# The scan of a Mamba-like block in two pairs of batches, and another order of each engine's work per batch

### What does this kernel compute?

```python
xz = jnp.einsum('bld,ed->ble', xn, W_in)            # 4 x 1024 x 128 in, 256 + 256 out
x_part, z = jnp.split(xz, 2, axis=-1)
x_conv = jax.nn.silu(_causal_depthwise_conv(x_part, conv_w, conv_b))    # 4 taps
def step(state, inp):                               # 16 states, 1024 steps, each batch alone
    u_t, xc_t, z_t = inp
    state = state @ A.T + u_t @ Bm.T
    out = (xc_t + state @ Cm) * jax.nn.sigmoid(z_t)
    return (state, out)
x = x + ga * (y @ W_out.T + h)     # then norm, router, top-k and experts on the result
```

### What was edited?

Every step of the scan now handles a pair of batches. Pair 0 (batches 0 and 1) has its seven products between batch 2's projections. Pair 1 has its first product between batch 3's gate projections and the other six in the first four output turns; those turns then use a single bank for their projections, since pair 1's products use the other. Powers of A are formed a batch earlier, batch 3's gate projections come before the output turns, holding the gates and scaling w_out move behind the moments of batches 2 and 3, GpSimd's first two base sums come earlier, and ScalarE reads a batch's gates behind its other work. The widths of the other products and copies change from four batches to two in the same way as the ones shown.

```diff
-        sc_bank, out_bank, tr3_bank, router_bank = bank[2:6], bank[6:8], bank[0], bank[1]
+        sc_bank, tr3_bank, router_bank = bank[2:6], bank[0], bank[1]
+        out_bank = [bank[6]] * HALF + [bank[7], bank[6]] * (HALF // 2)
...
+                pool.wait_ge(xn_ready, n + 1)
...
+            pool.wait_ge(gates_ready, 1)
+            base(0)
+            base(1)
...
-            pool.wait_ge(xn_ready, 2 * B)
-            pool.wait_ge(gates_ready, 1)
-            pool.wait_ge(state_ready, 1)
-            base(0)
-            base(1)
...
             for b in range(B):
                 for m in range(M):
                     conv_start(b, m)
-                    if b in (1, 2):
-                        power_step(b, m)
-                    if b + 2 < B:
-                        first_norm(b + 2, m)
+                    if b < 2:
+                        power_step(b + 1, m)
                 if b + 1 < B:
                     second_norm(b + 1)
-                    gate_part(b, 0)
-                    if b >= 1:
-                        power_step(b, 2)
+                if b < 2:
+                    power_step(b + 1, 2)
+                    first_norm(b + 2, 0)
+                if b + 1 < B:
                     transposed(b + 1)
-                    gate_part(b, 1)
-                    if b == 2:
-                        act.wait_ge(pow_mm, 12)
-                        act.activation(last_pad[:, :, PAD:], small_bank[:, 0:2 * (P + S)].rearrange(
-                            "p (r t) -> p r t", r=2), ACT.Copy).then_inc(pow_ready, 1)
+                if b == 1:
+                    act.wait_ge(pow_mm, 12)
+                    act.activation(last_pad[:, :, PAD:], small_bank[:, 0:2 * (P + S)].rearrange(
+                        "p (r t) -> p r t", r=2), ACT.Copy).then_inc(pow_ready, 1)
+                if b < 2:
+                    first_norm(b + 2, 1)
+                for m in range(M):
+                    gate_part(b, m)
 
             seed(0)
             seed(1)
-            gate_part(B - 1, 0)
...
             for n in range(1, UNITS + 4):
                 if n + 1 < UNITS:
                     seed(n + 1)
-                if n == 1:
-                    gate_part(B - 1, 1)
                 if 0 <= n - 2 < UNITS - 1:
                     third_norm(n - 2)
                 if 0 <= n - 3 < UNITS - 1:
...
+            def scan_product(p, k):
+
+                pair = slice(PAIR * p, PAIR * (p + 1))
+                pe.wait_ge(scan_step, 7 * p + k + 1)
...
-                        ins = pe.matmul(small_bank[:, 0:B * 16], last_pad[:, 0, PAD - S * i:PAD - S * i + P],
-                                        y1v[:, :, :, i], start=(i == 0), stop=(i == STEPS - 1))
+                        ins = pe.matmul(small_bank[:, 0:PAIR * 16], last_pad[:, 0, PAD - S * i:PAD - S * i + P],
+                                        y1v[:, pair, :, i], start=(i == 0), stop=(i == STEPS - 1))
...
-            rows_over(0)
-            for b in range(B):
-                x_part(b, 0)
-                if b in (1, 2):
-                    power_product(b, 0)
+            def scan_rows(b):
 
                 if b == 0:
                     pe.wait_ge(pow_ready, 6)
...
                                     xn_t[:, b % 2, i, :], start=(i == 0), stop=(i == STEPS - 1))
                 ins.then_inc(scan_in, 1)
 
+            rows_over(0)
+            for b in range(B):
+                if b == 2:
+                    scan_product(0, 0)
+                x_part(b, 0)
+                if b < 2:
+                    power_product(b + 1, 0)
+                elif b == 2:
+                    scan_product(0, 1)
                 x_part(b, 1)
-                if b in (1, 2):
-                    power_product(b, 1)
+                if b < 2:
+                    power_product(b + 1, 1)
+                elif b == 2:
+                    scan_product(0, 2)
+                    scan_product(0, 3)
+                scan_rows(b)
+                if b < 2:
+                    power_product(b + 1, 2)
+                elif b == 2:
+                    scan_product(0, 4)
                 if b + 1 < B:
-                    z_part(b, 0)
-                    if b >= 1:
-                        power_product(b, 2)
                     rows_over(b + 1)
-                    z_part(b, 1)
-                if b == 2:
+                if b == 1:
                     pe.wait_ge(pow_ready, 12)
                     pe.wait_ge(const_ready, 7)
                     for r in (1, 2):
                         ins = pe.matmul(small_bank[:, (r - 1) * (P + S):r * (P + S)], select_last[:, :],
                                         powers[:, r, :], start=True, stop=True)
                     ins.then_inc(pow_mm, 1)
-            for k in range(7):
-                scan_product(k)
+                elif b == 2:
+                    scan_product(0, 5)
+                z_part(b, 0)
+                if b == 2:
+                    scan_product(0, 6)
+                elif b == B - 1:
+                    scan_product(1, 0)
+                z_part(b, 1)
...
             def states_out(n):
 
                 b, hf = n // 2, n % 2
-                if n == 0:
-                    pe.wait_ge(state_ready, 1)
+                if n % (2 * PAIR) == 0:
+                    pe.wait_ge(state_ready, n // (2 * PAIR) + 1)
...
                 b = k1 // 2
                 pe.wait_ge(y_ready, 2 * (k1 + 1))
                 pe.wait_ge(wout_ready, B)
-                if k1 >= 2:
+                if 1 <= k1 < HALF:
+                    pe.wait_ge(x1_ready, k1)
+                elif k1 > HALF:
                     pe.wait_ge(x1_ready, k1 - 1)
                 for k in range(HALF):
                     for m in range(M):
-                        ins = pe.matmul(out_bank[k1 % 2][:, k * D:(k + 1) * D],
+                        ins = pe.matmul(out_bank[k1][:, k * D:(k + 1) * D],
                                         y_pair[:, k1 % 2, k // 2, m, (k % 2) * CH:(k % 2 + 1) * CH],
                                         wout_g[:, b, m, :], start=(m == 0), stop=(m == M - 1))
...
             for n in range(UNITS + 4):
                 if n < UNITS:
                     states_out(n)
-                if n < M:
-                    z_part(B - 1, n)
+                if n < HALF:
+                    scan_product(1, (1, 2, 4, 5)[n])
                 if 1 <= n <= UNITS:
                     project(n - 1)
+                if n == 1:
+                    scan_product(1, 3)
                 if 0 <= n - 3 < UNITS:
                     normalised(n - 3)
+                if n == HALF - 1:
+                    scan_product(1, 6)
                 if n >= 4:
                     router(n - 4)
             pe.wait_ge(in_r2, 32)
...
+            def second_moments(b):
+
+                order.after(tile_moments(1, lambda j: hs[:, b, j, :], st2, b))
+                mean_variance(1, st2, b)
+            def columns(t, p):
+                return t[:, PAIR * p:PAIR * (p + 1), :].rearrange("p b C -> p (b C)")
+
+            def scan_at(p, k):
+                dve.wait_ge(scan_mm, 7 * p + k)
+
+            def first_states(p):
+                dve.wait_ge(scan_in, PAIR * (p + 1))
+                dve.tensor_copy(columns(y1, p), y_bank[:, PAIR * p * CH:PAIR * (p + 1) * CH]).then_inc(scan_step, 1)
+
+            def second_states(p):
+                scan_at(p, 1)
+                dve.tensor_copy(columns(y2, p), small_bank[:, 0:16 * PAIR]).then_inc(scan_step, 1)
+
...
+            def first_carried(p):
+                scan_at(p, 7)
+                dve.tensor_tensor(columns(y1, p), columns(y1, p), small_bank[:, 0:PAIR * CH], ALU.add
+                                  ).then_inc(state_ready, 1)
+
+            second_moments(0)
+            first_moments(2)
+            mean_variance(0, st1, 2)
+            first_moments(3)
+            mean_variance(0, st1, 3)
+            second_moments(1)
+            conv_taps(0, 0)
+            conv_taps(0, 1)
+            second_moments(2)
+            hold_gate(0, gate_a_parts)
+            conv_taps(1, 0)
+            conv_taps(1, 1)
+            first_states(0)
+            second_moments(3)
+            second_states(0)
             for b in range(B):
...
+                gated_w_out(b)
+            conv_tap(2, 0, 1)
+            third_states(0)
+            third_carried(0)
+            conv_tap(2, 0, 2)
+            second_carries(0)
+            conv_tap(2, 0, 3)
+            second_carried(0)
+            conv_tap(2, 1, 1)
+            first_carries(0)
+            conv_tap(2, 1, 2)
+            first_carried(0)
+            conv_tap(2, 1, 3)
+            conv_taps(3, 0)
+            first_states(1)
+            conv_taps(3, 1)
+            second_states(1)
...
+                if n == 0:
+                    third_states(1)
+                elif n == 1:
+                    third_carried(1)
+                elif n == 2:
+                    second_carried(1)
+                elif n == 3:
```

(64 more changed lines are left out.)

### What does the profiler show before the change?

One profiled execution on the slowest core, in us unless ns is written; L12 is line 12 of the kernel. 1 busy time (PEld: TensorE's weight loads), 2 busy tenths in 40 slices (PEclk: granted clock), 3 DMA queues, 4 the chain that ended last, 5 costly groups with the idle time before them and its releaser, 6 DMA issues.

```text
span 209.6 us, 4048 instructions
## 1 busy us (share of the span) xinstructions
PE 163.4 (78%) x1430; PEld 118.8 (57%) x1430; DVE 138.1 (66%) x434; ACT 108.8 (52%) x238; POOL 95.0 (45%) x106
## 2 busy tenths in 40 slices
PE   0857691997796996799999997630489599999994
PEld 0532450562453476456987784200249498999994
DVE  3599899939859046752899996768695653332162
ACT  2377859478939531025378998821333355542100
POOL 4584999036420300080499996000577854424200
PEclk9995597699999997559999999996557999999999
DMA  5978800000000000000012111200014456400073
GB/s 152 367 195 248 257 6 0 0 3 0 2 0 0 3 0 0 0 2 3 0 50 92 65 50 68 86 0 0 21 46 151 135 148 181 131 0 3 3 267 136
DMA packets 12195, 15.04 MB, mean 72 GB/s; under 512 B 2192, under 2 KB 9104, under 8 KB 12176
## 3 DMA queue, kind: packets, MB, share of 16 engines
q1 hardware_dynamic: 11664, 13.75, 20.1%
q0 software_dynamic: 512, 1.05, 2.0%
HBM read 10.59 MB, written 4.19 MB: 71 GB/s over the span
## 4 chain that ended last, share of the span: by engine, by line
PE 51%; DVE 23%; POOL 10%; issue 5%; DMA 4%; ACT 4%; SPq 1%; POOLq 0%; DVEq 0%; ACTq 0%
PE duo L995 8%; PE duo L810 7%; POOL gate_z L457 6%; DVE conv L1096 5%; PE duo L1014 5%; PE bank L913 5%; PE duo L798 4%; PE duo L980 4%; PE duo L899 3%; DMA xs<-in_x 3%; PE duo L885 3%; PE bank L995 3%; DVE st L1068 2%; DVE conv L1098 2%; PE bank L824 2%
## 5 line engine op out<-in xcount | busy, mean ns | idle before, releaser
L377 POOL TENSOR_TENSOR rstd<-var,minus_half 128x8 f32<-128x8 f32 (+1 forms) x16 | 21.5, 1343 | 25.4 <-DVE var L1076 15.2
L1096 DVE SCALAR_TENSOR_TENSOR conv<-duo,vec,conv 128x896 f32<-128x896 f32 (+2 forms) x24 | 24.3, 1013 | 6.7 <-ACT conv L560 6.2
L457 POOL DMA_INDIRECT gate_z<-norm_rows,slot_row x16 | 17.5, 1091 | 22.4 <-DVE slot_row L1286 17.8
L810 PE MATMUL duo<-xn_t,win_t 128*128 128x512 f32 x32 | 19.3, 733 | 8.5 <-DVE conv L1098 8.5
L1014 PE MATMUL duo<-gate_z,experts 128*128 128x128 f32 x128 | 17.7, 298 | 0.7 <-issue 0.7
L412 POOL TENSOR_TENSOR hs<-hs,gates 128x512 f32<-128x512 f32 x8 | 10.2, 1274 | 17.3 <-DVE y L1199 17.3
L1014 PEld LDWEIGHTS duo<-gate_z,experts 128*128 128x128 f32 x128 | 16.6, 211 | 1.9 <-issue 1.9
L995 PE MATMUL duo<-gate_z,conv 128*128 128x128 bf16 x288 | 16.9, 219 | 0.0
L995 PEld LDWEIGHTS duo<-gate_z,conv 128*128 128x128 bf16 x288 | 16.3, 98 | 0.2 <-issue 0.2
L798 PE MATMUL duo<-xn_t,win_t 128*128 128x512 f32 x32 | 16.2, 632 | 0.0
L913 PE MATMUL bank<-wout_g,y 128*128 128x128 f32 x128 | 16.2, 280 | 0.0
(11 more groups left out here) (205 smaller groups left out, 350.3 us busy)
## 6 DMA issues: line engine op xcount, KB each, us to landing
experts<-in_w SPq DMA_DIRECT2D x48, 128.0 KB, 3.0
norm_rows<-xhat SPq DMA_DIRECT2D x8, 256.0 KB, 2.0
out<-hs SPq DMA_DIRECT2D x7, 256.0 KB, 2.5
xs<-in_x SPq DMA_DIRECT2D x3, 512.0 KB, 7.1
xs<-in_x SPq DMA_DIRECT2D x2, 256.0 KB, 3.5
y<-in_w_mod SPq DMA_DIRECT2D x1, 384.0 KB, 4.1
win_t<-in_w_in_t SPq DMA_DIRECT2D x1, 256.0 KB, 7.3
gate_z<-norm_rows,slot_row POOLq DMA_INDIRECT x16, 3.0
```

What stands on the lines that cost most here:

```text
L377: ins = pool.tensor_tensor(r, var[:, kind, b, j0:j0 + n], minus_half[:, 0:n], ALU.pow)
L457: pool.indirect_dma_start(out=picked[:, t // B, t % B, :], out_offset=None, in_=norm_rows, in_offset=bass.IndirectOffsetOnAxis(ap=slot_row ...
L810: ins = pe.matmul(dest[:, hf * W:(hf + 1) * W], win_t[:, INNER + m * P:INNER + (m + 1) * P], xn_t[:, b % 2, hf * HALF:(hf + 1) * HALF, :], ...
L1096: dve.scalar_tensor_tensor(out=acc[:, s * CH:], in0=src[:, 0:far], scalar=tap, in1=acc[:, s * CH:], op0=ALU.mult, op1=ALU.add)
```

### What were the times without the change?

| what | value |
|---|---|
| median of 3 runs | 210.44 us (210.26 to 211.51) |
| profiled execution | 211.4 us, span 209.6 us |
| TensorE busy | 163.4 us (78%) |
| VectorE busy | 138.1 us (66%) |
| ScalarE busy | 108.8 us (52%) |
| GpSimd busy | 95.0 us (45%) |
| mean granted TensorE clock | 0.886 of full |

### Faster or slower?

The kernel now needs 4.1% more time.

| kernel | median us | ratio to the kernel before | 95% interval |
|---|---|---|---|
| before, same chip | 210.35 | 1 | |
| changed | 218.81 | 1.0414 | 1.0343 to 1.0485 |

The change makes the kernel slower by 8.46 us. The profiled execution took 218.69 us, its span is 216.9 us against 209.6. TensorE's busy time rises from 163.4 to 170.9 us, the mean granted clock is 0.89 against 0.886.

The account below looks back on a forecast made before the run. It took TensorE and VectorE alternating through the same PSUM halves, then the serial scan behind batch 3, as the bound; a first sum 2 to 3 us earlier against 3 to 4 us lost gave about +1 us: 211.5 us, range 206 to 216.5.

Parts of the forecast that it names:

- the first residual sum 2 to 3 us earlier: Ahead of the output turns: batch 2's lengthening set against the shorter stretch behind it brings the first sum 2 to 3 us earlier.
- the forecast's +1 us: Whole kernel: the earlier first sum and the loss in the output stretch sum to about +1 us, inside 1%.
- Batch 2 some 6.5 us longer: Batch 2: pair 0's seven products stand in order between its projections and VectorE's taps wait; about 6.5 us longer.
- The stretch from there to the first sum about 9 us shorter: Batch 2's end to first sum: 5.7 us of batch 3's gate projections and 3 to 4 us of scan waits go.
- 3 to 4 us lost in the output turns: First four output turns: pair 1's products, about 6 us, go in and batch 2's states wait; 3 to 4 us lost.
- Holding the gates off batch 0's start counted as nothing: Batch 0's start: holding the gates, some 2.4 us, moves behind batch 2's moments, so no gain is counted.
- The strongest way to slower, strict order at every turn: Batch 2 and output turns: products wait in strict order at every turn, giving 216 us; chance of slower 0.35.

### Why was the prediction wrong?

The main cause of the 8.46 us is the place of pair 1's scan in the output turns. With the same products and VectorE steps put between batch 3's taps, ahead of the turns, the kernel took 213.53 us, 1.0138 of the kernel before instead of 1.0414: 5.6 us less. That run kept the single bank of the first turns, and its turns took 27.01 us from first to last residual sum against 26.98 in the kernel before, so the bank is not the cause. 3.7 us of the whole are one order in TensorE's queue, shown by projecting turn 3 before turn 4's states product: 215.73 us. The other 2.9 us that remain with pair 1 out of the turns are not split further by a run. Known of them is this: the new order of batches 0 to 2 alone, with the scan in one piece, took 212.17 us (1.5 us more than before); with pair 0's products and steps left out of batch 2, batch 3 began 5.3 us earlier; and the way from there to the first sum is 3.0 us shorter than before. These three overlap and do not add up to the 2.9 us.

The prediction said 211.5 us, range 206 to 216.5. It forecast a wash of two terms, the first residual sum 2 to 3 us earlier and 3 to 4 us lost in the turns. In the profiled execution the first became a delay of 1.92 us and the second a loss of 6.00 us. The delay is not firm: another execution that does the same up to there, of the kernel that projects turn 3 first, has its first sum at 100.05, level with the kernel before (100.23); but neither is 2 to 3 us early. Against the forecast's +1 us the last sum came 7.92 us later. By the middles of its terms, 6.0 us of that gap lie in the stretch before the first sum and 2.5 us in the turns, and batch 2 was 1.6 us shorter than forecast.

- **Batch 2 some 6.5 us longer: mechanism right, size a little high.** Batch 3's first tap comes 4.93 us later, 1.62 us of it already at batch 2's first tap. VectorE waits for the scan products between its taps, 0.8 to 0.9 us at a time, and TensorE's products stand ahead of the next projection. With pair 0's steps left out, batch 3 begins at 75.03 us, as before (75.43).
- **The stretch from there to the first sum about 9 us shorter: this is the step that failed.** The 9 us were batch 3's two gate projections, at the 3.71 and 1.98 us that they took, and 3 to 4 us of the scan's waits. The stretch went from 24.80 us (75.43 to 100.23) to 21.79 (80.36 to 102.15), 3.0 us. Taking out a projection that ran at the low clock did not take out the low clock: the changed kernel has a granted clock of 0.62 between 88.8 and 102.2 us, and other work pays for it. The second scan product took 3.58 us where pair 0's took 1.84, the second states product 2.08 where later ones take 1.16, the first projection 3.71 where later ones take 2.05: 4.3 us together. The kernel before already had a low clock in this place (0.73 from 89.5 to 100.2; the prediction's 0.77 is of the stretch up to 89.0, ahead of the 3.71 us projection), and that it would go with the projections was assumed, not read. The rest of the 6.0 us that are missing is not split by a run; on the changed kernel's way to the first sum TensorE also stands 2.21 us until ScalarE has read the second gate projection and formed the first inputs of the turns. With three products that nobody reads put into that stand, the scan and states products behind it were back at full speed, the stretch took 20.17 us, and the kernel 217.62 us, whose interval overlaps with the change's; in that execution the clock had already gone another way ahead of the three products, so the share of the clock in the final time stays open.
- **3 to 4 us lost in the output turns: mis-sized, 6.00 us.** The products' own time was counted; their order was not followed. 4.77 us come in one turn: the states product of turn 4 waits for pair 1's last step, which VectorE does behind the moments of turn 2, and it stands ahead of turn 3's projection, which has nothing to wait for. TensorE stands 2.16 us and then runs 5.86 us of work that takes 3.21 us at full clock. The two other traces with this stand, one without pair 0's steps and one with the three unread products, have the slow work behind it too (2.14 us, then 2.08 and 3.78 us; 2.15 us, then 1.80 and 3.78 us); the five traces without it have a granted clock of 1.00 between 107 and 122 us, where these turns lie. The prediction did name the wait of batch 2's states for the scan, but not that other work stands behind it.
- **Holding the gates off batch 0's start counted as nothing: right.** Batch 0's taps begin 2.61 us earlier and batch 1's 0.35 us later, since the gates are now held right ahead of batch 1's taps.
- **The strongest way to slower, strict order at every turn: the right mechanism** with 216 us, 2.8 us too little. What the 216 us were added up from is not stated; the 2.65 us that the low clock cost behind the one long wait (5.86 instead of 3.21) are named nowhere in it.

The Trainium skill, in "TensorE: Matmul & The Clock Gate" (Architectural detail), says that TensorE's queue can pull weight loads ahead of products under way. That does not help here: in the turn with the 2.16 us of standing no product of the ready projection ran ahead of the waiting one.

### What carries over to other kernels?

When steps of a chain are put into another loop's gaps, follow each engine's order and ask, for every new wait, what ready work stands behind it; a wait that is short by itself costs the work behind it too. Look for the gaps in the very turns that are to take the steps: the prediction read 13.89 of 14.00 us from later turns, and in the first ones of the kernel before TensorE was busy for 10.22 of 10.80 us and VectorE for 10.46. There was next to no gap to offer, and here the chain cost less ahead of the turns, where it looks serial (1.0138 of the kernel before against 1.0414). And take the terms of a stretch at the clock that the rows of that stretch show, until a run shows that it changes.

### What did the runs show of the hardware?

Half the columns made the scan's two longest groups of products hardly shorter: by the timelines the first took 2.06 us with 64 columns for four batches (at 76.34 us in the kernel before) and 1.88 us with 32 for two (at 56.55 in the changed one), the second 1.95 us with 8 columns (at 78.71) and 1.84 with 4 (at 60.06), sixteen weight loads each and a granted clock of 1.00. The Trainium skill, in "TensorE: Matmul & The Clock Gate" (LDWEIGHTS), prices a weight load by its columns alone, about 107 ns for 128; an estimate from that figure is 1.7 us for sixteen, and pair 0's rows lie 0.1 to 0.2 us above it. At a granted clock of 0.50 the second group took 3.58 us for pair 1.

TensorE's clock changed between its levels (1.2 and 2.4 GHz) with no idle gap in the records. In the kernel with three unread products of 512 columns ahead of the turns, TensorE was busy for all of 16.00 us from 86.0 to 102.0. The granted clock was 0.54 from 88.1 to 91.6, under a gate projection and the first of the unread products, 0.99 from 92.0 to 98.3, under the rest of them, two groups of states products and scan products of 4 and 2 columns, and 0.50 from 98.5 to 101.5, under an output projection and what follows it. A busy TensorE in the rows is no sign that it keeps its clock.
